# Moving a second layer's weight fetches, its copies to HBM and one operand split to other places in a pipelined expert kernel, with later buffers 32 bytes further

## What was changed

- SyncE keeps the high parts of the second layer's weights after the weight load of step 5 of `lead`, and the low parts and `a21` after that of step 6; before, all six transfers were issued ahead of the load of step 5. The waits of ScalarE and VectorE for these transfers (`l_out`) go from the start of the first `whole` to just ahead of the split of T4.
- A fetch of the second layer comes in three parts with a semaphore each (`L_PARTS`), in place of two. The fetch for place 9 is issued ahead of the raw load of step 6, in place of behind it.
- The second layer's plain weights for the last tiles are fetched ahead of the last raw load, the fourth of them into `w_hi` and `w_lo` in place of `y_hi` and `y_lo`.
- ScalarE splits the next tile's T3 in the slice of j = 7, between the two silus, in place of in the place 9 slice behind `weights_down`. VectorE's half of that split stays at the start of place 9.
- VectorE makes the low parts of the second layer's B11 and B21 in slice 3 (one ahead of, one behind the first gate sum), in place of in slices 1 and 2.
- `l_bias` has 16 columns in place of 4, so all that is allocated behind it lies 32 bytes further.

```diff
--- before.py
+++ after.py
@@ -55,7 +55,7 @@
 
 
 L_A11, L_S1, L_A12, L_S2, L_S3, L_S4, L_A22 = (QW * k for k in range(7))
-L_EARLY = 4 * QW
+L_PARTS = ((L_A11, L_A12), (L_A12, L_S3), (L_S3, 7 * QW))
 L_ROW = 7 * QW
 SLICES = (0, 1, 2, 3, None, 4, 5, 6, 7, None)
 LAYER_AT = (4, 9)
@@ -125,7 +125,8 @@
         d_hi = sb("d_hi", [P, DRING, D], F32R)
         d_lo = sb("d_lo", [P, DRING, D], F32R)
         w_bias = sb("w_bias", [P, NJ, NBIAS])
-        l_bias = sb("l_bias", [P, DC])
+
+        l_bias = sb("l_bias", [P, 16])[:, 0:DC]
         r_hi = sb("r_hi", [P, R_MATS], F32R)
         r_lo = sb("r_lo", [P, R_MATS], F32R)
 
@@ -182,7 +183,7 @@
         routing, onehot_ok, ranks_ok, places_ok = sem("routing"), sem("onehot_ok"), sem("ranks_ok"), sem("places_ok")
         numbers_ok, slots_ok, experts_ok, table_ok = sem("numbers_ok"), sem("slots_ok"), sem("experts_ok"), sem("table_ok")
         l_sum, l_hi_ok, l_ok, l_out = sem("l_sum"), sem("l_hi_ok"), sem("l_ok"), sem("l_out")
-        lw_in, plain_in = [sem("lw_in0"), sem("lw_in1")], sem("plain_in")
+        lw_in, plain_in = [sem(f"lw_in{part}") for part in range(len(L_PARTS))], sem("plain_in")
         w_in = [sem("w_in0"), sem("w_in1")]
         x_in = sem("x_in")
         s_in, s1_ok, s2_ok, s4_ok = sem("s_in"), sem("s1_ok"), sem("s2_ok"), sem("s4_ok")
@@ -287,9 +288,9 @@
 
         def plain_block(hi, m, c):
 
-            x_rows, y_rows = (x_hi, y_hi) if hi else (x_lo, y_lo)
+            x_rows, w_rows = (x_hi, w_hi) if hi else (x_lo, w_lo)
             row = {(0, 0): x_rows[:, X_T2, :], (0, 1): x_rows[:, X_T3, :], (1, 0): x_rows[:, X_T4, :],
-                   (1, 1): y_rows[:, X_T2, :]}[m // 2, c // 2]
+                   (1, 1): w_rows[:, 0, W_PLAIN:W_PLAIN + D]}[m // 2, c // 2]
             at = (m % 2) * QW + (c % 2) * P
             return row[:, at:at + P]
 
@@ -337,7 +338,7 @@
             sp.dma_start(cond_sb[:, :], cond).then_inc(cond_in, 16)
             sp.dma_start(con_a, consts_a).then_inc(con_a_in, 16)
             sp.dma_start(l1_raw, l1[:, 0:L_MATS]).then_inc(l1_in, 16)
-            sp.dma_start(l_bias[:, :], l1[:, L_BIAS:NL1]).then_inc(l1_in, 16)
+            sp.dma_start(l_bias, l1[:, L_BIAS:NL1]).then_inc(l1_in, 16)
 
             def expert(t):
                 return sp.value_load(table[0:1, bass.ds(T_EXPERT + t, 1)], min_val=0, max_val=E - 1)
@@ -378,13 +379,14 @@
                 for u in range(n):
                     sp.dma_start(out[b[u]], o_sb[:, u, :, :].rearrange("p d s -> p (d s)")).then_inc(stored[u], 16)
 
-            def keep_layer():
+            def keep_layer(half, rows):
 
                 sp.wait_ge(l_ok, 9)
-                for half, rows in enumerate((y_hi, y_lo)):
-                    for m in range(2):
-                        sp.dma_start(layer[m, half].rearrange("p (o q) -> p o q", o=NX),
-                                     rows[:, :, m * QW:(m + 1) * QW].bitcast(F32)).then_inc(l_out, 16)
+                for m in range(2):
+                    sp.dma_start(layer[m, half].rearrange("p (o q) -> p o q", o=NX),
+                                 rows[:, :, m * QW:(m + 1) * QW].bitcast(F32)).then_inc(l_out, 16)
+
+            def keep_a21():
                 for half, rows in enumerate((x_hi, x_lo)):
                     sp.dma_start(a21[half], rows[:, X_T4, :].bitcast(F32)).then_inc(l_out, 16)
 
@@ -393,18 +395,17 @@
                 sp.wait_ge(prod1_ok, NR * k + LAYER_AT[m])
                 sp.wait_ge(l_out, 96)
                 slot = LAYER_AT[m] % RING
-                for part, at in enumerate((slice(0, L_EARLY), slice(L_EARLY, L_ROW))):
+                for part, (first, end) in enumerate(L_PARTS):
+                    at = slice(first, end)
                     sp.dma_start(w_hi[:, slot, at].bitcast(F32), layer[m, 0, :, at]).then_inc(lw_in[part], 16)
                     sp.dma_start(w_lo[:, slot, at].bitcast(F32), layer[m, 1, :, at]).then_inc(lw_in[part], 16)
 
-            def load_plain_layer(half, x_rows):
+            def load_plain_layer(half, x_rows, w_rows):
                 for q, at in ((X_T2, L_A11), (X_T3, L_A12)):
                     sp.dma_start(x_rows[:, q, :].rearrange("p (m q) -> p m q", m=2).bitcast(F32),
                                  layer[:, half, :, at:at + QW].rearrange("m p q -> p m q")).then_inc(plain_in, 16)
                 sp.dma_start(x_rows[:, X_T4, :].bitcast(F32), a21[half]).then_inc(plain_in, 16)
-
-            def load_plain_last(half, y_rows):
-                sp.dma_start(y_rows[:, X_T2, :].rearrange("p (m q) -> p m q", m=2).bitcast(F32),
+                sp.dma_start(w_rows[:, 0, W_PLAIN:W_PLAIN + D].rearrange("p (m q) -> p m q", m=2).bitcast(F32),
                              layer[:, half, :, L_A22:L_ROW].rearrange("m p q -> p m q")).then_inc(plain_in, 16)
 
             def raw_free(t, j):
@@ -421,12 +422,15 @@
                     raw_free(0, j)
                     if j == 2:
                         load_x(1, ahead)
-                    if j == 5:
-                        keep_layer()
                     if k < NJ:
                         load_plain(here, k)
                     else:
                         load_blocks(after, k % NJ, sums_after)
+                    if j == 5:
+                        keep_layer(0, y_hi)
+                    if j == 6:
+                        keep_layer(1, y_lo)
+                        keep_a21()
 
             def whole(k, first, tail):
                 t = k + 1
@@ -448,26 +452,23 @@
                         sp.wait_ge(a_f_ok, k + 1)
                         sp.wait_ge(table_ok, 1)
                         load_x(t + 1, ahead)
-                    if j == NJ - 1:
+                    if j == NJ - 2:
                         load_layer(k, 1)
+                    if tail and j == NJ - 1:
+
+                        sp.wait_ge(prod1_ok, last_slice)
+                        sp.wait_ge(table_ok, 1)
+                        load_plain_layer(0, x_hi, w_hi)
+                        load_plain_layer(1, x_lo, w_lo)
                     raw_free(t, j)
                     if plain:
                         load_plain(after, m % NJ)
                     else:
                         load_blocks(here if m < NJ else after, m % NJ, sums_here if m < NJ else sums_after)
-                if tail:
-
-                    sp.wait_ge(prod1_ok, last_slice)
-                    sp.wait_ge(table_ok, 1)
-                    load_plain_layer(0, x_hi)
-                    load_plain_layer(1, x_lo)
                 sp.wait_ge(gate2_ok, last_slice)
                 sp.wait_ge(table_ok, 1)
                 sp.wait_ge(o_ok, drained)
                 sp.wait_ge(table_ok, 1)
-                if tail:
-                    load_plain_last(0, y_hi)
-                    load_plain_last(1, y_lo)
                 store(G, back)
 
             def tile(t, n, back):
@@ -709,6 +710,7 @@
                         y_there(X_T1)
                         blocks(gate_ps, i % RING, L_S1, y_hi, y_lo, X_T1, True)
                         pe.wait_ge(silu_ok, NJ * t + SLICES[i - 1] + 1)
+                        pe.wait_ge(lw_in[1], 32 * (2 * k + m + 1))
                         y_there(X_B21)
                         blocks(other, i % RING, L_A12, y_hi, y_lo, X_B21, True)
                         pe.wait_ge(one_ok, r + 1)
@@ -719,7 +721,7 @@
                         low_rank(other, R_B + m * P, 0).then_inc(prod2_ok, 1)
                         downs(range(lo_n, behind))
                         pe.wait_ge(half_ok, r + 1)
-                        pe.wait_ge(lw_in[1], 32 * (2 * k + m + 1))
+                        pe.wait_ge(lw_in[2], 32 * (2 * k + m + 1))
                         y_there(X_T3)
                         blocks(chain, i % RING, L_S3, y_hi, y_lo, X_T3, False).then_inc(chain7_ok, 1)
                         downs(range(behind, hi_n))
@@ -902,9 +904,6 @@
 
             def whole(k, first, tail):
                 t = k + 1
-                if first:
-
-                    act.wait_ge(l_out, 96)
                 for i, j in enumerate(SLICES):
                     r = NR * k + i
                     chain = chain_ps[i % 2]
@@ -921,6 +920,8 @@
                     if i == 0 and first:
                         split_hid(k, G, NJ - 1)
                         split_block(t, X_B22)
+
+                        act.wait_ge(l_out, 96)
                         split_block(t, X_T4)
                     if i == 3:
                         for q in (X_T3, X_T1, X_T2, X_T4):
@@ -959,7 +960,6 @@
                         if i == NR - 1 and tail:
                             split_x(t + 1, G, 2)
                         elif i == NR - 1:
-                            split_block(t + 1, X_T3)
                             split_block(t + 1, X_B22)
                             split_block(t + 1, X_T4)
                         if layer_m == 0:
@@ -972,6 +972,8 @@
                     act.wait_ge(up2_ok, r + 1)
                     nc.scalar.activation(silu[:, j % 2, HALF:N], up2[:, :], ACT.Silu,
```

(13 more changed lines are left out.)

## The computation

```python
def _L0_cond_ref(x, opcode_onehot, W_up, b_up, W_gate, b_gate, W_down, b_down):
    expert = jnp.argmax(opcode_onehot, axis=-1)
    wu, bu = (W_up[expert], b_up[expert])
    wg, bg = (W_gate[expert], b_gate[expert])
    wd, bd = (W_down[expert], b_down[expert])
    up = jnp.einsum('bsd,bhd->bsh', x, wu) + bu[:, None, :]
    gate = jnp.einsum('bsd,bhd->bsh', x, wg) + bg[:, None, :]
    hidden = jax.nn.silu(up) * gate
    return jnp.einsum('bsh,bdh->bsd', hidden, wd) + bd[:, None, :]

def _L1_cond_ref(x, w, W_base, b_base, As, Bs):
    out = jnp.einsum('btc,oc->bto', x, W_base) + b_base
    h = jnp.einsum('btc,erc->bter', x, As)
    lora = jnp.einsum('bter,eor,be->bto', h, Bs, w)
    return out + lora * 2.0

x = x + _L0_cond_ref(x, cond_8, W_up, b_up, W_gate, b_gate, W_down, b_down)   # x (128, 128, 512), cond_8 (128, 8)
x = x + _L1_cond_ref(x, cond_8, W_base, b_base, As, Bs)                       # E 8, H 1024, R 16
```

## Baseline

| | |
|---|---|
| time, median of 3 runs | 2755.23 us (2753.53 to 2763.88) |
| the profiled execution | 2751.52 us, span 2749.7 us |
| TensorE (PE) busy | 2605.7 us, 95% of the span |
| VectorE (DVE) busy | 1970.0 us, 72% |
| ScalarE (ACT) busy | 1551.3 us, 56% |
| GpSimd (POOL) busy | 333.5 us, 12% |
| HBM read, written | 472.95 MB, 71.30 MB |
| mean granted clock of TensorE | 0.987 |

### Profiler output for the unedited kernel

One profiled execution on the slowest core, in us unless ns is written; L12 is line 12 of the kernel. 1 busy time (PEld: TensorE's weight loads), 2 busy tenths in 40 slices (PEclk: granted clock), 3 DMA queues, 4 the chain that ended last, 5 costly groups with the idle time before them and its releaser, 6 DMA issues.

```text
span 2749.7 us, 55929 instructions
## 1 busy us (share of the span) xinstructions
PE 2605.7 (95%) x17912; PEld 2443.6 (89%) x17912; DVE 1970.0 (72%) x3235; ACT 1551.3 (56%) x2892; POOL 333.5 (12%) x388
## 2 busy tenths in 40 slices
PE   6899999999999999999999999999999999999998
PEld 5788988888888899989898999899889998999998
DVE  6777878778887777777777777777777774544555
ACT  4456555565565556666666666656666653444454
POOL 3333333333333100000000000000000000000000
PEclk9999999999999999999999999999999999999999
DMA  6767676777766655545555545555545554434454
GB/s 220 258 238 261 239 266 235 247 250 251 263 242 246 212 190 192 187 168 181 189 191 191 187 167 183 189 181 193 195 163 187 189 175 161 134 116 126 153 167 146
DMA packets 255467, 545.07 MB, mean 198 GB/s; under 512 B 64433, under 2 KB 69681, under 8 KB 255281
## 3 DMA queue, kind: packets, MB, share of 16 engines
q1 hardware_dynamic: 236832, 476.97, 51.0%
q0 software_dynamic: 18432, 67.12, 6.8%
q10 hardware_dynamic: 144, 0.28, 0.0%
HBM read 472.95 MB, written 71.30 MB: 198 GB/s over the span
## 4 chain that ended last, share of the span: by engine, by line
PE 67%; DMA 9%; SPq 7%; DVE 7%; issue 6%; ACT 3%; DVEq 1%; ACTq 0%
PE y_ps L567 6%; PE y_ps L568 6%; PE y_ps L569 6%; PE up_ps L567 6%; PE up_ps L569 6%; PE up_ps L568 6%; DMA w_lo<-layer 5%; PE gate_ps L567 5%; PE gate_ps L569 5%; PE gate_ps L568 5%; PE pair_ps L567 5%; PE pair_ps L568 4%; PE pair_ps L569 4%; DMA w_bias<-we_dram 3%; SPq L346 2%
## 5 line engine op out<-in xcount | busy, mean ns | idle before, releaser
L1123 DVE TENSOR_TENSOR w_lo<-w_raw,w_hi 128x1792 fp32r<-128x1792 f32 (+1 forms) x281 | 515.8, 1836 | 195.1 <-ACT w_hi L806 191.3
L806 ACT ACTIVATE w_hi<-w_raw 128x1792 fp32r<-128x1792 f32 (+1 forms) x281 | 428.3, 1524 | 71.1 <-DMA w_bias<-we_dram 67.8
L567 PE MATMUL y_ps<-hid_hi,d_hi 128*128 128x512 f32 (+2 forms) x1120 | 423.2, 378 | 4.4 <-DVE hid_lo L1123 4.3
L567 PE MATMUL up_ps<-x_hi,w_hi 128*128 128x256 f32 (+2 forms) x1328 | 393.1, 296 | 33.1 <-DVE x_lo L1123 22.7
L568 PE MATMUL y_ps<-hid_lo,d_hi 128*128 128x512 f32 (+2 forms) x1120 | 419.6, 375 | 0.0
L569 PE MATMUL y_ps<-hid_hi,d_lo 128*128 128x512 f32 (+2 forms) x1120 | 416.4, 372 | 0.0
L569 PE MATMUL up_ps<-x_hi,w_lo 128*128 128x256 f32 (+2 forms) x1328 | 390.1, 294 | 0.0
L568 PE MATMUL up_ps<-x_lo,w_hi 128*128 128x256 f32 (+2 forms) x1328 | 390.0, 294 | 0.0
L567 PE MATMUL gate_ps<-x_hi,w_hi 128*128 128x256 f32 (+2 forms) x1120 | 331.7, 296 | 4.6 <-DVE gate L1379 4.5
L568 PE MATMUL gate_ps<-x_lo,w_hi 128*128 128x256 f32 (+2 forms) x1120 | 329.2, 294 | 0.0
L569 PE MATMUL gate_ps<-x_hi,w_lo 128*128 128x256 f32 (+2 forms) x1120 | 329.1, 294 | 0.0
(11 more groups left out here) (209 smaller groups left out, 6131.9 us busy)
## 6 DMA issues: line engine op xcount, KB each, us to landing
w_raw<-we_dram SPq DMA_DIRECT2D x433, 256.0 KB, 2.8
w_raw<-sums SPq DMA_DIRECT2D x208, 512.0 KB, 3.7
w_raw<-we_dram SPq DMA_DIRECT2D x208, 384.0 KB, 4.2
x_raw<-xt_dram SPq DMA_DIRECT2D x132, 256.5 KB
made<-we_dram POOLq DMA_DIRECT2D x64, 512.0 KB, 4.0
sums<-made POOLq DMA_DIRECT2D x64, 512.0 KB, 4.5
out<-late SPq DMA_DIRECT2D x128, 256.0 KB, 4.8
w_hi<-layer SPq DMA_DIRECT2D x52, 512.0 KB, 5.5
```

Source lines behind the costliest of these rows:

```text
L567: nc.tensor.matmul(ps, left_hi, right_hi, start=start, stop=False, skip_group_check=more)
L806: nc.scalar.activation(out, raw, ACT.Copy).then_inc(done, 1)
L1123: nc.vector.tensor_tensor(out, raw, hi, ALU.subtract).then_inc(done, 1)
```

## Expected

The prediction took TensorE to bound the kernel, with its idle time what counts: 51 + 17 + 9 + 3 - 12 = 68 us off, so 2687 us, 8 times in 10 between 2668 and 2716.

## Measured

Faster: a run takes 3.6% less time than it did.

The kernel after takes 2655.91 us (median; 2653.62 to 2659.69) against 2754.38 us for the kernel before on the same chip: ratio 0.9643, 95% interval 0.9609 to 0.9677, 98.5 us less. The forecast was 2687 us with a range that ended at 2668 us, so the gain is larger than forecast by half.

A forecast was written before the change was run, and what follows sets the result against it.

The forecast's parts named there:

- The step that failed: Whole kernel: TensorE is busy for 95% of the span, so its idle time counts, nearly all in its list of waits.
- The T3 split: Second layer's second slice: moving ScalarE's split a slice earlier ends TensorE's up2 sum wait, all 51 us in 25 waits.
- The shift by 32 bytes: Operands 32 bytes further: priced at zero; the strongest counter-case had engines slower by a few per cent in all 26 tiles.
- The fetch: Second layer's second slice: issued ahead of 1.15 MB of raw weights, in smaller parts; 17 of 18.3 us go.
- Lead and tail: Lead: TensorE's second wait for x_lo, 10.8 us, shrinks by 9; the tail's 4.3 us shrinks by 3.
- The low parts of B11 and B21: Slice 3: B21's low part, now behind B11's and the gate sum, comes late; 0.45 us a tile, 12 us lost.

## Looking back

### Why the prediction was wrong: the main cause was right, two gains outside the waits were missed

**The step that failed.** The forecast took TensorE's idle time, read from its list of waits, to be all that counts, with the shift by 32 bytes at zero. For the idle time that was nearly right: it fell by 62.8 us, and 68 us were forecast. But TensorE's busy time fell by 34.4 us as well, from 2605.7 to 2571.3 us for the same matmuls, and the forecast had nothing for it. Two things make up these 34 us (to within 2 us, one change at a time): 19.9 us of busy time went with the T3 split moved alone, because stretches at the low clock went, and 16.8 us came back when the shift alone was taken out. That the idle time came out so close is in part luck, since larger gains and a wait that grew, both left out of the forecast, nearly cancelled.

**The T3 split (forecast: all of 51 us).** The forecast said that VectorE's T3 split stood still for ScalarE's, which came too late in the second layer's last slice, and that moving ScalarE's part one slice ahead would end TensorE's stall of 2.0 us a tile. This is the main cause of the outcome. Moved alone in the kernel before, the split took 64 us off (ratio 0.9767); put back alone in the kernel after, it cost 47 us of 98 (51 by ratios). The mechanism was right; its term was too small by 13 us as seen from the kernel before.

**The clock (not in the forecast).** The granted clock of the kernel before falls to the 1.2 GHz level right behind the stall, at the start of 15 of 25 whole tiles: in 1128.00 to 1131.40 us it was 0.52, with 19 matmuls where an undisturbed tile starts 30. With the T3 split moved alone, one of 16 low stretches was left, and it lay behind the 25 tiles; with it put back alone, 19 came, 18 of them at the start of a tile. The stall is what brings them. They cost 22.0 us in 25 tiles before and 1.5 after. What they are worth by themselves in the time of the kernel no run isolates: with the split put back alone, 27 us more at the low clock stood against 29 us less in slice 2. The forecast priced the stall by its own length only. The Trainium skill, "TensorE: Matmul & The Clock Gate", section "HAM oscillation — how this bites in real kernels", tells of a loop whose wait in every turn lets the clock fall again in every turn; the trace agrees in that, with low stretches at the start of 15 of 25 tiles and of none once the stall was gone; the waits there are 3 to 5 us long, and here steps of 2.3 to 3.2 us did it, in some tiles only.

**The shift by 32 bytes (forecast: zero).** It made the 256-column matmuls on w_hi and w_lo follow each other in 117 in place of 120 ns: 19 us of excess less in 25 tiles, in a kernel where TensorE is busy for 95% of the span. With only the bias in its 16 bytes again the step was 120 ns, the busy time 16.8 us and the time 9 to 11 us longer; in the kernel before, the shift alone gave 8 us (ratio 0.9972, 0.9951 to 0.9992). The forecast had a price for the shift only where it would slow an engine down. The trace of the kernel before held the hint: y_hi as moving operand took 120 ns a step against w_hi and 117 ns against r_hi, which lay 32 bytes off that grid.

**The fetch (forecast: 17 us).** Its place was right and its worth too, but the second in part by luck. In the 25 tiles TensorE lost 25.1 us at the start of places 4 and 9, of which the forecast read only the row with 18.3 us. Put back alone, the old fetch cost 13 us (17 by ratios), and added to the T3 split alone the new one gave 16 us. With the rest of the change in, the old fetch makes TensorE wait for 18.9 us, and slice 2 gives back 6.5 us of them, which the forecast left out.

**Lead and tail (forecast: 9 and 3 us).** The lead took 6.5 us less, the first whole tile 4.5 us and what follows the whole tiles 5 us: right, a little small. TensorE's second wait for x_lo, from which 9 of 10.8 us were to go, is gone. In all ten traces the lead is 6 to 12 us shorter with the copies to HBM in their new place and the tail 3 to 7 us; the first whole tile takes 84.7 to 91.7 us with no such order, so its 4.5 us may be chance. What is left there in the kernel after, from its waits between 85 and 125 us, the first of them for the copies to HBM:

```profile
ACT x_hi L808 <- DMA a<-x_lo: 4.2, 1, 4.2
...
PE up_ps L568 <- ACT half L941: 4.5, 1, 4.5
```

**The low parts of B11 and B21 (forecast: 12 us lost).** Right. With them back in slices 1 and 2, and all else as changed, slice 3 took 9.37 in place of 9.84 us, and the kernel ran in 2640.72 us, 10 to 15 us faster than the change as a whole (12 us by the 25 tiles).

**What was given back (not in the forecast).** The gains above add up to more than 98 us, since TensorE's wait in slice 2 for `half`, ScalarE's copy of the up sum, grew from 13.8 to 35.9 us in 25 tiles, with what hangs on it. In the kernel after, ScalarE's and SyncE's timelines around slice 2 (which begins at about 1178) show where it comes from:

```profile
1180.86 1.70 ACT L808 ACTIVATE w_hi<-w_raw 128x1792 fp32r<-128x1792 f32 x1 [1.15 <-DMA w_bias<-we_dram]
1182.47 0.36 ACT L938 ACTIVATE five<-gate_ps 128x256 f32<-128x256 f32 x1
1182.73 0.47 ACT L941 ACTIVATE half<-up_ps,w_bias 128x256 f32<-128x256 f32 x1
```

```profile
1164.91 2.21 SPq L380 DMA_DIRECT2D out<-late  x4
1175.20 0.37 SPq L367 DMA_DIRECT2D w_raw<-we_dram  x1
...
1176.82 0.33 SPq L370 DMA_DIRECT2D w_bias<-we_dram  x1
```

```profile
1182.71 0.39 PE L570 MATMUL y_ps<-hid_hi,d_lo 128*128 128x512 f32 x1
1183.25 0.38 PE L568 MATMUL up_ps<-x_hi,w_hi 128*128 128x256 f32 x1
```

SyncE ends its stores at 1167.1, then spends 8 us on the register values of the next tile (its buffer was free at about 1169.9, when VectorE's d_lo of slice 0 ended), and issues the raw weights only at 1175.20. They land about 4 us after the last issue, ScalarE starts w_hi 1.15 us late, `half` comes behind it, and TensorE waits. This chain starts at the end of place 9 and has its own length: SyncE issues these weights 12.6 us behind the start of a tile in the mean before, and 12.7 us after. ScalarE stood idle for them in 12 of the 25 tiles before, 0.6 us in the mean, and in all 25 after, 2.0 us. Whatever makes slices 0 to 2 shorter, the higher clock and the shorter step included, is partly waited off here: before, of nine tiles with a whole low stretch in slice 0 (8.5 to 8.6 us long) eight had no wait ahead of S3 in slice 2, and the ten without one (7.1 us) waited 0.4 to 1.3 us there. That the register loads are the part of the chain to shorten is argued from these lines; it was not tried.

In sum for the 25 tiles: forecast 51 + 17 - 12 = 56 us; measured 55 for the up2 sum, 25 for the fetches, 20 for the clock, 19 for the steps and 6 for slice 2's S1, less 22 for `half`, 11 for the low-rank products and 12 for smaller ones, which is 80 to 81 us (rounded terms). The forecast's range ended at 2668 us because it held no term that could make the gain larger than the waits in the list.

### What to carry to other kernels

A stall that comes back in every turn of a loop should be priced with what the granted clock does behind it: look at the clock in the stretch that follows, not only at the length of the wait. A list of waits covers the idle time alone: set the busy time of the same instructions beside it, which fell here by 34.4 of 97 us. Then follow the freed time to the next chain with a length of its own, here SyncE's stores, register values and late weight load, since part of the gain ends there and terms measured one at a time don't add up. And where a change moves buffers, compare the steps between the starts of like matmuls, since the busy time does not tell a shorter step from a higher clock: 3 ns in 120 is 2.5% of a stage that TensorE bounds.

### What the hardware showed that was not expected

The step between 256-column matmuls (float32 operands marked fp32r, 128 by 128 weights) depends on how the weights lie against the moving operand. From the buffer sizes, w_hi and w_lo start on a grid of 64 bytes, and the change takes x_hi, hid_hi and y_hi off it by 32:

| | weights against moving operand | step, median |
|---|---|---|
| before, x_hi and w_hi | same grid | 120 ns |
| after | 32 bytes apart | 117 ns |
| after, w_hi moved by 32 bytes as well | same grid | 120 ns |
| before, y_hi and r_hi | 32 bytes apart | 117 ns |

It is not a gain at all widths: 384-column matmuls went from 173 to 175.5 ns, and those of 512 columns on d_lo from 228 to 235 ns. In the means that is 2.4 ns less on 420 matmuls of a tile against 4.9 ns more on 32, some 26 us against 4 us in 25 tiles. So the wider matmuls take back only a small part. That the shift by itself is worth only some 10 us has a second reason: waits grow when the steps shrink. With only the bias in its 16 bytes again TensorE was busy for 16.8 us longer, but idle for 5.1 us less (76.1 in place of 81.2). The Trainium skill, "SBUF — State Buffer", section "Who interferes with whom", gives TensorE two read ports, one for the moving operand and one for the weight load, and calls them independent; by that, the place of one against the other should not matter, and here it does, by 2.5%, so the measurement decides. What inside the memory makes the difference no run here shows.

Short idle times were enough for the clock to fall: steps of 2.3 to 3.2 us in place 9, in part with a wait for the fetch some 8 us ahead, and TensorE busy in between, were followed by low stretches in 15 tiles and not in ten others with the same stall (2.26 us). Waits for the fetch alone, with steps of 0.9 to 2.7 us in 11 tiles of the kernel before with the T3 split moved, were followed by none at the start of the next tile.
